# Attention scores contracted over the rank of 64, two heads side by side in two row groups of the TensorE array

## The chip, the cores and the metric

The kernel runs on one core of a Trainium2 chip. The metric is the device time of one execution in microseconds (us); the time of a kernel is the median of its runs. A profile of one more execution shows what each engine did: PE is TensorE (PEld its weight loads), ACT is ScalarE, DVE is VectorE, POOL is GpSimd, and SP (SyncE) issues most of the transfers.

## What is computed

32 sequences of 256 tokens with 128 features go through two transformer layers with a layer norm behind each part. This case is about the first attention, which has 16 heads of rank 64:

```
xq = einsum('btd,hrd->bthr', x, Q)            # Q, K: 16 x 64 x 128
xk = einsum('bud,hrd->buhr', x, K)
scores = einsum('bthr,buhr->bthu', xq, xk) / sqrt(128)
attn = softmax(scores, axis=3)
out = einsum('bthu,bud,hde->bte', attn, x, VO)    # VO: 16 x 128 x 128
x = layernorm(x + out)
```

Behind it come a mixture of 64 experts (8 per token, 64 places per expert over the whole input, so that the places are full after the first sequences) with a shared expert, a linear attention with 16 heads of 8, and a feed-forward network of width 512 with three hidden layers. All of it is float32.

## The kernel before

**Precision.** Most products are made of float32r operands, which TensorE multiplies in one pass. A value `v` is split into `vh`, a rounded copy that ACT writes, and `vl = v - vh`, which DVE or POOL writes. `three` (L528) issues the three products high x high, high x low and low x high into one sum. The weighting of the values (`weigh`, L616) takes plain float32 operands; each such product stands in the trace as two loads and two matmuls.

**Attention of one sequence.** At the start the kernel computes `A = Q^T K` for each head, a 128x128 matrix (L541), once for all sequences, and splits it (`Ah`, `Al`). The scores of a head are then `x A x^T`. Heads go in eight pairs `p`. For a pair:
- `y` (L545) forms `Y = A x` of both heads, six matmuls of 256 columns; ACT copies it to `yh` (`y_high`, L899), DVE makes `yl` (`y_low`, L1133).
- `guard` (L555) forms rough scores (high x high only) with the query token on the partitions, for one half `tc` of the tokens and both heads at a time, in the bank `G`; DVE reduces them to the negated row maximum `negm` (`row_max`, L1139). There are two such steps in a pair.
- `scores` (L564) forms the exact scores with the key token on the partitions, three matmuls of 512 columns (two heads of 256 queries) for each half `uc` of the keys, in the bank `S[uc]`. The contraction is over the 128 features.
- `minus_max` (L576) adds the negated maximum to both banks, eight bfloat16 matmuls of 128 columns against an identity.
- ACT takes the exponential (`exponentials`, L913), one bank at a time.
- `weigh` (L604) multiplies with `V`, which has a column of ones for the denominator; the banks `O[0]` and `O[1]` hold a head each, and DVE adds the normalised result to `acc` (`combine`, L1146 and L1151).

`V = x VO` is made in eight pieces of 512 columns for each sequence (`v_piece`, L587).

**Order of the work.** Nothing is planned by a program: each engine runs a list of instructions written out by hand, and semaphores (`Signal`, `wait`) tie the lists together. `interleave` (L90) walks through 18 positions: 0 is "start", then "scores" and "values" take turns for the eight pairs, 17 is "end". At each position the attention of sequence `a` is issued, and in the call `between()` a part of the middle of sequence `a-1` (`mid`: router, experts, linear attention) and of the last network of sequence `a-2` (`ffn`). So three sequences are under way, and one period of the loop finishes one sequence. On PE the position's attention comes first and `between()` last; on ACT and DVE `between()` comes first. The experts run in sequences 0 to 3 only; there the value of a flag skips them afterwards.

All eight banks of PSUM are taken: `Y`, `G`, `S[0]`, `S[1]`, `O[0]`, `O[1]`, `M` for `mid`, `F` for `ffn`.

## Time and profile before

| | |
|---|---|
| median of 3 runs | 2315.61 us (2315.4 to 2316.78) |
| span of the profiled execution | 2315.5 us |
| PE busy | 2246.0 us, 17386 matmuls |
| DVE busy | 1556.8 us |
| ACT busy | 1381.2 us |
| POOL busy | 709.6 us |
| matmuls of the scores (L572 to L574), of the guard (L561) | 1536 and 1024 |
| one sequence in the steady loop | 60.33 us |

The profiled execution's span and the median differ by 0.1 us, so that sums can be made against either. A matmul's duration includes the way through the array, which overlaps with the matmuls behind it; what one costs in a row of them is the distance from start to start, and this is read from the timeline. Idle time of an engine matters only where PE waits for it.

### The profile page before, as it was taken

To read this page: it belongs to the slowest core of one execution; us is meant where nothing else is said; L and a number is where in the kernel's file an instruction comes from. 1 tells how busy PE (TensorE), PEld (TensorE's weight loads), DVE (VectorE), ACT (ScalarE), POOL (GpSimd) and SP (SyncE) were. 2 spreads that over 40 slices of the span, in tenths; PEclk is the share of its full clock that TensorE was granted. 3 is DMA by queue.
4 is the path that set the end of the run, shared out by engine and by line. 5 is a ranking of instruction groups with operands and counts; after the bars stand their busy time and mean duration, and the time that the engine had idled before them with its cause. 6 is when DMAs were issued, how large, how long until landed. Compare 5 with 4: busy or idle time off the path is not lost.

```text
span 2315.5 us, 55153 instructions
## 1 busy us (share of the span) xinstructions
PE 2246.0 (97%) x17386; PEld 2069.5 (89%) x17387; DVE 1556.8 (67%) x5213; ACT 1381.2 (60%) x2926; POOL 709.6 (31%) x989
## 2 busy tenths in 40 slices
PE   8899999999999999999999999999999999999975
PEld 7798998989999999999999999999999999999974
DVE  5576767677766676666766766666666766776651
ACT  4465656565666666666666666666666666666643
POOL 3142424333232232322223232222332223233223
PEclk9899999999999999999999999999999999999986
DMA  3140403123000000000000000000000000000000
GB/s 105 48 121 21 142 13 111 56 72 98 7 7 7 7 5 7 7 7 7 7 7 7 7 7 7 4 5 7 7 7 7 7 7 7 7 7 7 3 4 5
DMA packets 53732, 56.51 MB, mean 24 GB/s; under 512 B 5841, under 2 KB 51633, under 8 KB 53553
## 3 DMA queue, kind: packets, MB, share of 16 engines
q1 hardware_dynamic: 44464, 43.26, 6.4%
q10 hardware_dynamic: 9216, 12.59, 1.8%
q8 instruction: 30, 0.49, 0.1%
q14 instruction: 22, 0.17, 0.0%
HBM read 51.63 MB, written 4.19 MB: 24 GB/s over the span
## 4 chain that ended last, share of the span: by engine, by line
PE 92%; issue 4%; POOL 2%; DVE 1%; ACT 1%; DMA 0%; POOLq 0%; SPq 0%; DVEq 0%; ACTq 0%
PE O L616 19%; PE G L561 5%; PE S L572 5%; PE F L842 5%; PE S L573 5%; PE S L583 5%; PE S L574 5%; PE F L845 5%; PE M L699 4%; PE Y L530 3%; PE Y L532 3%; PE Y L531 3%; PE S L530 2%; PE S L531 2%; PE S L532 2%
## 5 line engine op out<-in xcount | busy, mean ns | idle before, releaser
L1139 DVE TENSOR_REDUCE negm<-G 128x2 bf16<-128x512 f32 x512 | 351.7, 687 | 288.8 <-PE G L561 283.2
L616 PE MATMUL O<-V,Ex 128*128 128x129 f32 x4096 | 500.5, 275 | 0.1
L616 PEld LDWEIGHTS O<-V,Ex 128*128 128x128 f32 x4096 | 478.8, 192 | 0.3 <-issue 0.3
L913 ACT ACTIVATE Ex<-S 128x512 f32<-128x512 f32 x512 | 277.3, 593 | 196.5 <-PE S L583 195.9
L1151 DVE SCALAR_TENSOR_TENSOR acc<-O,rden,acc 128x128 f32<-128x128 f32 x960 | 292.7, 347 | 17.1
L899 ACT ACTIVATE yh<-Y 128x512 fp32r<-128x512 f32 x256 | 152.3, 595 | 153.2 <-PE Y L532 140.8
L444 POOL TENSOR_TENSOR a2l<-FF,a2h 128x512 fp32r<-128x512 f32 x128 | 162.7, 1283 | 228.5 <-ACT a2h L1078 223.9
L572 PE MATMUL S<-yh,xh 128*128 128x512 f32 x512 | 211.9, 414 | 0.0
L1055 ACT ACTIVATE FF<-F,sh 128x256 f32<-128x256 f32 x248 | 104.0, 471 | 175.4 <-PE F L845 175.0
L561 PE MATMUL G<-xh,yh 128*128 128x256 f32 x1024 | 207.9, 285 | 0.3 <-DVE negm L1139 0.3
L1133 DVE TENSOR_TENSOR yl<-Y,yh 128x512 fp32r<-128x512 f32 x256 | 175.9, 687 | 47.6 <-ACT yh L899 47.6
L573 PE MATMUL S<-yl,xh 128*128 128x512 f32 x512 | 201.7, 394 | 0.0
L574 PE MATMUL S<-yh,xl 128*128 128x512 f32 x512 | 201.0, 393 | 0.0
L561 PEld LDWEIGHTS G<-xh,yh 128*128 128x128 f32 x1024 | 175.8, 189 | 28.1 <-issue 4.0
L444 POOL TENSOR_TENSOR a1l<-FF,a1h 128x256 fp32r<-128x256 f32 x128 | 94.2, 736 | 287.1 <-ACT a1h L1050 287.1
L583 PEld LDWEIGHTS S<-ident_bf,negm 128*128 128x128 bf16 x2048 | 115.0, 98 | 69.2 <-issue 69.2
L444 POOL TENSOR_TENSOR a1l<-wgu_in,a1h 128x384 fp32r<-128x384 f32 x128 | 129.2, 1011 | 150.3 <-ACT a1h L950 150.3
L530 PE MATMUL Y<-xh,Ah 128*128 128x256 f32 x512 | 153.3, 300 | 7.8 <-issue 7.8
L583 PE MATMUL S<-ident_bf,negm 128*128 128x128 bf16 x2048 | 158.8, 220 | 0.0
L532 PE MATMUL Y<-xh,Al 128*128 128x256 f32 x512 | 145.3, 284 | 0.0
L531 PE MATMUL Y<-xl,Ah 128*128 128x256 f32 x512 | 144.9, 283 | 0.0
L438 POOL TENSOR_TENSOR veps<-mv,ln_eps 128x2 f32<-128x2 f32 x128 | 25.2, 197 | 379.7 <-DVE mv L1163 379.7
(275 smaller groups left out, 5771.2 us busy)
## 6 DMA issues: line engine op xcount, KB each, us to landing
wgu_in<-in_wgu SPq DMA_DIRECT2D x128, 192.0 KB, 2.3
wd_in<-in_wd ACTq DMA_DIRECT2D x64, 192.0 KB, 2.5
xT_in<-in_xT SPq DMA_DIRECT2D x32, 128.0 KB, 2.1
x_res<-in_x SPq DMA_DIRECT2D x32, 128.0 KB, 2.1
out<-yout SPq DMA_DIRECT2D x32, 128.0 KB, 1.8
stage_in<-in_h SPq DMA_DIRECT2D x8, 256.0 KB, 3.3
stage_in<-in_vo SPq DMA_DIRECT2D x4, 256.0 KB, 7.0
stage_in<-in_w SPq DMA_DIRECT2D x3, 256.0 KB, 2.7
```

The costliest lines, as they stand in the source:

```text
L444: nc.gpsimd.tensor_tensor(out, full, hi.bitcast(F32), ALU.subtract).then_inc(done.sem, 1)
L530: mm(out, wh, mh, start=True, stop=False)
L532: return mm(out, wl, mh, start=False, stop=True)
L561: ins = mm(G[:, j * T:(j + 1) * T], yh[:, p % 2, c:c + P], xh[:], start=True, stop=True)
L572: mm(S[uc][:], xh[:, u], yh[:, p % 2, :], start=True, stop=False)
L573: mm(S[uc][:], xh[:, u], yl[:, p % 2, :], start=False, stop=False)
L574: mm(S[uc][:], xl[:, u], yh[:, p % 2, :], start=False, stop=False)
L583: ins = mm(S[uc][:, c:c + P], negm[:, p % 2, tc, j:j + 1].to_broadcast([P, P]), ident_bf[:], start=False, stop=(j == 1 and tc == TC - 1))
L616: ins = mm(O[j][:, tc * T:tc * T + D + 1], Ex[:, p % 2, uc, c:c + P], V[:, uc, h, :], start=(uc == 0), stop=(uc == TC - 1))
L913: act_do(Ex[:, p % 2, uc, :], S[uc][:], ACT.Exp, scale=SCALE).then_inc(ex_sb.sem, 1)
L1139: v.tensor_reduce(negm[:, p % 2, tc, :], G[:].rearrange("p (j u) -> p j u", j=2), AX.X, ALU.max, negate=True).then_inc(negm_sb.sem, 1)
L1151: ins = v.scalar_tensor_tensor(out=acc[:, tc, :], in0=o[:, tc, 0:D], scalar=rden[:, h % 2, tc:tc + 1], in1=(x_res if h == 0 else acc)[:, t ...
```

## The change

`A = Q^T K` is not formed any more. The host lays `Q` and `K` out as 16 matrices of 128x128 (for each pair of heads the 64 rows of `Q` of both heads, then the 64 rows of `K` of both), and the kernel splits these into `Ah` and `Al`, straight from the tile they are loaded into. `y` now forms `[q | k]` of the pair: the first 256 columns are the queries, the second 256 the keys, with head 0 in partitions 0 to 63 and head 1 in partitions 64 to 127. Its six matmuls keep their shape.

`scores` and `guard` contract over 64 partitions: each head's matmul uses one half of the rows of the array (a row group) and writes a bank of its own. `scores` issues twelve matmuls of 256 columns, the two heads taking turns, where six of 512 stood; `S[j]` now holds a head instead of a half of the keys. `guard` is one step per pair, four matmuls of 256 columns that take turns between the banks `G` and `Y`. Since `Y` holds rough scores for a while, `y` of a later pair waits until DVE has reduced them. `minus_max` comes behind both, four matmuls of 256 columns. `weigh` is split by head, with `y` between its halves, and the exponentials go by head. The pieces 6 and 7 of `V` move from the first "values" to the "start". The constant `LATE` no longer moves work on DVE, only on ACT.

```diff
+            def half(j):
+                return slice(j * R, (j + 1) * R)
 
             def y(a, p):
 
-                wait(pe, yl_sb, a, p)
+                if p == 0:
+                    wait(pe, negm_sb, a, 0)
+                elif p == 1:
+                    wait(pe, yl_sb, a, 1)
+                else:
+                    wait(pe, negm_sb, a, 2 * p - 1)
                 if isinstance(a, int) and a == 0 and p % 2 == 0:
                     pe.wait_ge(al_sb.sem, p // 2 + 1)
-                for j in range(2):
-                    w = slice((2 * p + j) * D, (2 * p + j + 1) * D)
-                    ins = three(Y[:, j * T:(j + 1) * T], Ah[:, w], Al[:, w], xh[:], xl[:])
+                for n in range(2):
+                    w = slice((2 * p + n) * P, (2 * p + n + 1) * P)
+                    ins = three(Y[:, n * T:(n + 1) * T], Ah[:, w], Al[:, w], xh[:], xl[:])
                 ins.then_inc(y_ps.sem, 1)
 
-            def guard(a, p, tc):
+            def guard(a, p):
 
                 wait(pe, yh_sb, a, p + 1)
-                wait(pe, negm_sb, a, 2 * p + tc)
-                for j in range(2):
-                    c = j * T + tc * P
-                    ins = mm(G[:, j * T:(j + 1) * T], yh[:, p % 2, c:c + P], xh[:], start=True, stop=True)
+                wait(pe, negm_sb, a, 2 * p)
+                wait(pe, yl_sb, a, 2 if p == 0 else p + 1)
+                for tc in range(TC):
+                    for j in range(2):
+                        ins = mm((G, Y)[j][:, tc * T:(tc + 1) * T], yh[half(j), p % 2, tc * P:(tc + 1) * P],
+                                 yh[half(j), p % 2, T:2 * T], start=(tc == 0), stop=(tc == TC - 1),
+                                 skip_group_check=True)
                 ins.then_inc(g_ps.sem, 1)
 
-            def scores(a, p, uc):
+            def scores(a, p):
 
                 wait(pe, yl_sb, a, p + 1)
                 if p == 0:
-                    wait(pe, v_sb, a, 5 + uc)
+                    wait(pe, v_sb, a, 6)
                 else:
-                    wait(pe, ex_sb, a, 2 * p + uc - 1)
-                u = slice(uc * P, (uc + 1) * P)
-                mm(S[uc][:], xh[:, u], yh[:, p % 2, :], start=True, stop=False)
-                mm(S[uc][:], xh[:, u], yl[:, p % 2, :], start=False, stop=False)
-                mm(S[uc][:], xl[:, u], yh[:, p % 2, :], start=False, stop=False)
-
-            def minus_max(a, p, uc):
-
-                if uc == 0:
-                    wait(pe, negm_sb, a, 2 * p + 2)
+                    wait(pe, ex_sb, a, 2 * p)
+                for uc in range(TC):
+                    u = slice(T + uc * P, T + (uc + 1) * P)
+                    for n, (k, q) in enumerate(((yh, yh), (yh, yl), (yl, yh))):
+                        for j in range(2):
+                            mm(S[j][:, uc * T:(uc + 1) * T], k[half(j), p % 2, u], q[half(j), p % 2, 0:T],
+                               start=(uc == 0 and n == 0), stop=False, skip_group_check=True)
+
+            def minus_max(a, p):
+
+                wait(pe, negm_sb, a, 2 * p + 2)
                 for j in range(2):
+                    by_key = S[j][:].rearrange("p (u t) -> p u t", u=TC)
                     for tc in range(TC):
-                        c = j * T + tc * P
-                        ins = mm(S[uc][:, c:c + P], negm[:, p % 2, tc, j:j + 1].to_broadcast([P, P]), ident_bf[:],
-                                 start=False, stop=(j == 1 and tc == TC - 1))
-                ins.then_inc(s_ps.sem, 1)
+                        ins = mm(by_key[:, :, tc * P:(tc + 1) * P], negm[:, p % 2, tc, j:j + 1].to_broadcast([P, P]),
+                                 ident_bf[:].unsqueeze(1).to_broadcast([P, TC, P]), start=False, stop=(tc == TC - 1),
+                                 skip_group_check=True)
+                    ins.then_inc(s_ps.sem, 1)
 
...
@@ -623,30 +629,27 @@
                     y(a, 0)
                     for n in range(4):
                         v_piece(a, n)
-                    guard(a, 0, 0)
                     y(a, 1)
                     for n in range(4, 6):
                         v_piece(a, n)
-                    guard(a, 0, 1)
+                    guard(a, 0)
+                    for n in range(6, 8):
+                        v_piece(a, n)
                 elif part == "scores":
-                    scores(a, p, 0)
+                    scores(a, p)
                     if p + 1 < HP:
-                        guard(a, p + 1, 0)
-                    scores(a, p, 1)
-                    minus_max(a, p, 0)
-                    minus_max(a, p, 1)
+                        guard(a, p + 1)
+                    minus_max(a, p)
                 elif part == "values":
+                    if p > 0:
+                        weigh(a, 2 * p - 2)
                     if p + 2 < HP:
                         y(a, p + 2)
-                    if p + 1 < HP:
-                        guard(a, p + 1, 1)
-                    if p == 0:
-                        v_piece(a, 6)
-                        v_piece(a, 7)
-                    else:
-                        weigh(a, p - 1)
+                    if p > 0:
+                        weigh(a, 2 * p - 1)
                 else:
-                    weigh(a, HP - 1)
+                    weigh(a, H - 2)
+                    weigh(a, H - 1)
...
+            act.wait_ge(xT_ld.sem, 16)
+            act_do(xh[:], xT_in[:], ACT.Copy).then_inc(xh_sb.sem, 1)
             for n in range(4):
-                act.wait_ge(a_ps.sem, n + 1)
-                act_do(Ah[:, n * 512:(n + 1) * 512], (M, F, O[0], O[1])[n][:], ACT.Copy).then_inc(ah_sb.sem, 1)
-                if n == 0:
-                    act.wait_ge(xT_ld.sem, 16)
-                    act_do(xh[:], xT_in[:], ACT.Copy).then_inc(xh_sb.sem, 1)
+                w = slice(n * PIECE, (n + 1) * PIECE)
+                act.wait_ge(qk_ld[n].sem, 16)
+                act_do(Ah[:, w], qk_in[:, w], ACT.Copy).then_inc(ah_sb.sem, 1)
...
 
             def exponentials(a, p):
-                for uc in range(TC):
-                    wait(act, s_ps, a, 2 * p + uc + 1)
-                    wait(act, av_ps, a, 2 * p - 2)
-                    act_do(Ex[:, p % 2, uc, :], S[uc][:], ACT.Exp, scale=SCALE).then_inc(ex_sb.sem, 1)
+                for j in range(2):
+                    wait(act, s_ps, a, 2 * p + j + 1)
+                    wait(act, av_ps, a, 2 * p + j - 3)
...
-            def row_max(a, p, tc):
-                wait(dve, g_ps, a, 2 * p + tc + 1)
+            def row_max(a, p):
+
+                wait(dve, g_ps, a, p + 1)
                 wait(dve, s_ps, a, 2 * p - 2)
-                v.tensor_reduce(negm[:, p % 2, tc, :], G[:].rearrange("p (j u) -> p j u", j=2), AX.X, ALU.max,
-                                negate=True).then_inc(negm_sb.sem, 1)
+                for j in (1, 0):
+                    v.tensor_reduce(negm[:, p % 2, :, j], (G, Y)[j][:].rearrange("p (t u) -> p t u", t=TC), AX.X,
+                                    ALU.max, negate=True).then_inc(negm_sb.sem, 1)
 
...
+                        row_max(a, p + 1)
                 elif part == "values":
                     between()
-                    if p + 1 < HP:
-                        row_max(a, p + 1, 1)
-                    if p + 2 < HP and p != LATE:
+                    if p > 0:
+                        combine(a, 2 * p - 2)
+                    if p + 2 < HP:
                         y_low(a, p + 2)
-                    if p >= 1:
-                        combine(a, 2 * p - 2)
-                        if p > 1:
-                            combine(a, 2 * p - 1)
-                    if p == LATE:
-                        y_low(a, p + 2)
+                    if p > 0:
+                        combine(a, 2 * p - 1)
...
```

Two places on PE show the move. The first is the scores of one pair in the fill of the pipeline (the third pair of the first sequence), before the change: `S0` and `S1` are the two banks of scores, `G` the bank of the guard.

```order
L572 MATMUL S0<-yh,xh 128x512 [waits ex_sb,yl_sb]
L573 MATMUL S0<-yl,xh 128x512
L574 MATMUL S0<-yh,xl 128x512
L561 MATMUL G<-xh,yh 128x256 [waits negm_sb,yh_sb]
L561 MATMUL G<-xh,yh 128x256
L572 MATMUL S1<-yh,xh 128x512 [waits ex_sb,yl_sb]
L573 MATMUL S1<-yl,xh 128x512
L574 MATMUL S1<-yh,xl 128x512
L583 MATMUL S0<-ident_bf,negm 128x128 [waits negm_sb]
L583 MATMUL S0<-ident_bf,negm 128x128 x3
L583 MATMUL S1<-ident_bf,negm 128x128 x4
```

And the scores of the same pair in the changed kernel; `guard` (four matmuls) and `minus_max` (four) follow.

```order
L580 MATMUL S0<-yh 128x256 [waits ex_sb,yl_sb]
L580 MATMUL S1<-yh 128x256
L580 MATMUL S0<-yl,yh 128x256
L580 MATMUL S1<-yl,yh 128x256
L580 MATMUL S0<-yh,yl 128x256
L580 MATMUL S1<-yh,yl 128x256
L580 MATMUL S0<-yh 128x256
L580 MATMUL S1<-yh 128x256
L580 MATMUL S0<-yl,yh 128x256
L580 MATMUL S1<-yl,yh 128x256
L580 MATMUL S0<-yh,yl 128x256
L580 MATMUL S1<-yh,yl 128x256
```

Six matmuls of 512 columns have become twelve of 256 that take turns between the banks, and the guard no longer stands between them. The second place is the "values" part of that pair. Before, on PE (`O0` and `O1` are the banks of the two heads):

```order
L530 MATMUL Y<-xh,Ah 128x256 [waits al_sb,yl_sb]
L531 MATMUL Y<-xl,Ah 128x256
L532 MATMUL Y<-xh,Al 128x256
L530 MATMUL Y<-xh,Ah 128x256
L531 MATMUL Y<-xl,Ah 128x256
L532 MATMUL Y<-xh,Al 128x256
L561 MATMUL G<-xh,yh 128x256 [waits negm_sb,yh_sb]
L561 MATMUL G<-xh,yh 128x256
L616 MATMUL O0<-V,Ex 128x129 [waits comb,ex_sb]
L616 MATMUL O0<-V,Ex 128x129 x3
L616 MATMUL O1<-V,Ex 128x129 [waits comb]
L616 MATMUL O1<-V,Ex 128x129 x3
```

The same part of the pair before it in the changed kernel, again on PE:

```order
L622 MATMUL O0<-V,Ex 128x129 [waits v_sb,ex_sb]
L622 MATMUL O0<-V,Ex 128x129 x3
L531 MATMUL Y<-xh,Ah 128x256 [waits negm_sb]
L532 MATMUL Y<-xl,Ah 128x256
L533 MATMUL Y<-xh,Al 128x256
L531 MATMUL Y<-xh,Ah 128x256
L532 MATMUL Y<-xl,Ah 128x256
L533 MATMUL Y<-xh,Al 128x256
L622 MATMUL O1<-V,Ex 128x129 [waits v_sb,ex_sb]
L622 MATMUL O1<-V,Ex 128x129 x3
```

The second guard step has gone from here, `y` stands between the two heads' weightings, and it waits for a row maximum (`negm_sb`) and not for `yl`.

## Rows read from the trace of the kernel before

**Rows 1.** The page: busy time of the engines, and the chain by engine.

```profile
PE 2246.0 (97%) x17386; PEld 2069.5 (89%) x17387; DVE 1556.8 (67%) x5213; ACT 1381.2 (60%) x2926; POOL 709.6 (31%) x989
...
PE 92%; issue 4%; POOL 2%; DVE 1%; ACT 1%; DMA 0%; POOLq 0%; SPq 0%; DVEq 0%; ACTq 0%
```

**Rows 2.** Busy time by windows, one steady period: window, length, engines, clock, DMA.

```profile
1513.66:1573.99 60.33, 60.33 (x486) 55.61 (x483) 41.69 (x137) 37.35 (x76) 17.58 (x27) 1.00 0.02 7
```

**Rows 3.** Timeline of PE, one pair's scores: start, length (us), engine, line, operation.

```profile
1523.98 0.40 PE L572 MATMUL S<-yh,xh 128*128 128x512 f32 x1
...
1524.68 0.40 PE L561 MATMUL G<-xh,yh 128*128 128x256 f32 x2
1524.92 0.40 PE L572 MATMUL S<-yh,xh 128*128 128x512 f32 x1
...
1525.62 0.62 PE L583 MATMUL S<-ident_bf,negm 128*128 128x128 bf16 x8
1526.05 0.37 PE L842 MATMUL F<-a1h,h1h 128*128 128x256 f32 x1
1526.25 0.28 PE L845 MATMUL F<-a1l,h1h 128*128 128x256 f32 x1
1526.37 0.28 PE L842 MATMUL F<-a1h,h1h 128*128 128x256 f32 x1
```

**Rows 4.** The page, costliest groups: weight loads, mean ns of one.

```profile
L616 PEld LDWEIGHTS O<-V,Ex 128*128 128x128 f32 x4096 | 478.8, 192 | 0.3 <-issue 0.3
...
L561 PEld LDWEIGHTS G<-xh,yh 128*128 128x128 f32 x1024 | 175.8, 189 | 28.1 <-issue 4.0
...
L583 PEld LDWEIGHTS S<-ident_bf,negm 128*128 128x128 bf16 x2048 | 115.0, 98 | 69.2 <-issue 69.2
```

**Rows 5.** Timeline of PE, plain float32 products of 64 and 129 columns.

```profile
1513.66 0.61 PE L735 MATMUL M<-rw,x1T 128*128 128x64 f32 x4
1514.08 0.37 PE L817 MATMUL F<-x3h,w1h 128*128 128x256 f32 x1
...
1521.72 1.95 PE L616 MATMUL O<-V,Ex 128*128 128x129 f32 x16
1523.42 0.36 PE L817 MATMUL F<-x3h,w1h 128*128 128x256 f32 x1
1523.62 0.29 PE L818 MATMUL F<-x3l,w1h 128*128 128x256 f32 x1
```

**Rows 6.** Timeline of PE at the program's start, at the lower clock.

```profile
8.52 2.07 PE L541 MATMUL M<-FF,Ex 64*128 64x128 f32 x8 [8.52 <-DMA FF<-in_k]
...
12.09 3.62 PE L541 MATMUL O<-FF,Ex 64*128 64x128 f32 x16
15.64 0.58 PE L530 MATMUL Y<-xh,Ah 128*128 128x256 f32 x1
16.02 0.41 PE L531 MATMUL Y<-xl,Ah 128*128 128x256 f32 x1
```

**Rows 7.** The page, costliest groups: the row maxima on DVE.

```profile
L1139 DVE TENSOR_REDUCE negm<-G 128x2 bf16<-128x512 f32 x512 | 351.7, 687 | 288.8 <-PE G L561 283.2
```

**Rows 8.** Timeline of ACT behind the second hidden layer.

```profile
1544.52 0.84 ACT L1055 ACTIVATE FF<-F,sh 128x256 f32<-128x256 f32 x2 [1.23 <-PE F L845]
...
1552.11 0.42 ACT L1042 ACTIVATE qe<-qmin 128x256 f32<-128x256 f32 x1
```

**Rows 9.** Timeline of POOL behind it.

```profile
1552.60 0.73 POOL L483 TENSOR_TENSOR qf<-qmax,qe 128x256 f32<-128x256 f32 x1 [2.27 <-ACT qe L1042]
1553.29 2.54 POOL L444 TENSOR_TENSOR a2l<-FF,a2h 128x512 fp32r<-128x512 f32 x2
```

**Rows 10.** Timeline of PE over the same stage.

```profile
1544.20 0.28 PE L845 MATMUL F<-a2l,h2h 128*128 128x256 f32 x1
...
1555.54 0.36 PE L854 MATMUL F<-a2h,w3h 128*128 128x256 f32 x1
1556.10 0.28 PE L854 MATMUL F<-a2h,w3h 128*128 128x256 f32 x1
```

More of the change, by code:

```diff
@@ L313, in build @@
         const_sb, half_sb, ones_sb = sig("const_sb"), sig("half_sb"), sig("ones_sb")
-        small_ld, qk_ld = sig("small_ld"), sig("qk_ld")
+        small_ld = sig("small_ld")
+        qk_ld = [sig(f"qk_ld{i}") for i in range(4)]
         vo_ld = [sig(f"vo_ld{i}") for i in range(4)]
@@ L602, in v_piece, with weigh @@
                 three((S + O)[n % 4][:], xh[:, u], xl[:, u], VOh[:, w], VOl[:, w]).then_inc(v_ps.sem, 1)
-            def weigh(a, p):
-                wait(pe, ex_sb, a, 2 * p + 2)
+            def weigh(a, h):
+                p, j = h // 2, h % 2
+                wait(pe, ex_sb, a, h + 1)
                 if p == 0:
                     wait(pe, v_sb, a, 8)
-                for j in range(2):
-                    h = 2 * p + j
-                    if h >= 2:
-                        wait(pe, comb, a, h - 1)
-                    for tc in range(TC):
-                        c = j * T + tc * P
-                        for uc in range(TC):
-                            ins = mm(O[j][:, tc * T:tc * T + D + 1], Ex[:, p % 2, uc, c:c + P], V[:, uc, h, :],
-                                     start=(uc == 0), stop=(uc == TC - 1))
-                    ins.then_inc(av_ps.sem, 1)
+                else:
+                    wait(pe, comb, a, h - 1)
+                for tc in range(TC):
+                    for uc in range(TC):
+                        c = uc * T + tc * P
+                        ins = mm(O[j][:, tc * T:tc * T + D + 1], Ex[:, p % 2, j, c:c + P], V[:, uc, h, :],
+                                 start=(uc == 0), stop=(uc == TC - 1))
+                ins.then_inc(av_ps.sem, 1)
             def attention(part, a, p, more, between):
@@ L921, in attention @@
                     y_high(a, 1)
-                    for n in range(4, 6):
+                    for n in range(4, 8):
                         v_copy(a, n)
@@ L1400, in by_feature @@
         return s.reshape(-1, 128).T
+    qk = np.stack([g["L0_attn_Q"], g["L0_attn_K"]]).reshape(2, heads // 2, 2 * rank, d)
     wqkv = g["L1_attn_Wqkv"]
```

46 lines of the change are left out of this document (16 added, 30 removed).

## Prediction

> **What bounds the kernel now.** I read the page first: PE is busy for 97% of the span and holds 92% of the chain that ended last, while DVE has 67% and ACT 60% [rows 1]. Then one steady period by windows: 60.33 us long, PE busy for all 60.33 of it at a granted clock of 1.00, the 2.4 GHz level; DVE 41.69, ACT 37.35, POOL 17.58 [rows 2]. So in the loop the time is the sum of the distances between PE's starts, and a microsecond saved on PE is a microsecond of the period until another engine is late. The waits agree: of the row maxima it is DVE that waits for the guard, 283.2 us over the span [rows 7], not PE for DVE.
>
> Next the timeline, since the distances count and not the durations. Three score matmuls of 512 columns take 0.70 us (1523.98 to 1524.68), two guard matmuls 0.24, the other three score matmuls 0.70 (to 1525.62), the eight of `minus_max` 0.43 (to 1526.05) [rows 3]. For a pair that is 1.40 + 0.48 + 0.43 us, the guard having two such steps. A matmul of 256 columns costs 0.12 (1526.25 to 1526.37); the first one behind another kind of operand costs 0.20, so a change of kind costs 0.08 [rows 3, 5].
>
> **The change, part by part.** There are 8 pairs in each of 32 sequences, 256 in all.
>
> *Scores and guard.* Six matmuls of 512 columns become twelve of 256, and four of the guard stay four, all over 64 rows. If two heads stream side by side, the sixteen cost eight turns. The trace holds no two row groups at once, so I bound a turn from both sides: 0.12, the price of one matmul of 256 columns [rows 3], if they overlap fully; 0.24 if not at all. Then scores and guard cost 0.96 to 1.92 instead of 1.88. I take 0.12 a turn, the row that it is nearest to when both halves do work: saved 0.92 us a pair. What speaks against it are the weight loads. The change doubles those of the scores from six to twelve. A load of four-byte operands lasts 189 to 192 ns, one of bfloat16 98 [rows 4], and products that are short show what it costs in a stream: four of 64 columns take 0.42 us, 0.105 each, and sixteen of 129 columns 1.70 us, 0.106 each [rows 5]. Twice the columns, the same price: there the load sets the pace. Overlap of the matmuls alone is then worth nothing; the loads of the two halves must overlap as well. That is the first rival.
>
> On this the Trainium skill has two things to say. "TensorE: Matmul & The Clock Gate", section "LDWEIGHTS (loading the stationary operand)", gives a load's time by its columns, however few rows it fills, as columns over 1.2 GHz; by that figure sixteen loads one after another are an estimated 1.71 us and nearly nothing is gained. In its part on packing small matmuls ("Measured speedup vs the span model") four row groups of 32 rows ran 3.07 times as fast as one after the other; by that the estimate for a turn lies some way above the 0.12, and the rest of the sum does not use it.
>
> *`minus_max`.* Four bfloat16 matmuls of 256 columns at 0.12 instead of eight of 128 in 0.43: 0.48, so 0.05 more.
>
> *Row groups in and out.* Once a pair PE goes from 128 rows to 64 and once back. The only such step in the trace is at the start, at the lower clock (1.2 GHz; 256 columns take 0.21 us there): the last product over 64 rows starts at 15.29 (12.09 + 3.62 less its own 0.42) and the first over 128 at 15.64, 0.35 instead of 0.21 [rows 6]. That is 0.14 more, and the kind of operand changes there too. At the upper clock half of it is 0.07. From below, 0 to 0.08 as for a change of kind; from above an emptied array: a matmul of 256 columns lasts 0.28 where the next may start after 0.12 [rows 3, 10], 0.16 left, and its load of 0.19 [rows 4] can't run ahead, 0.35. I take 0.10 each, 0.20 a pair, near the row of the start, and keep 0 and 0.35.
>
> *Order in "values".* `weigh`, `y`, `weigh` instead of `y`, guard, `weigh`: one more change from plain float32 to float32r, 0.08 a pair [rows 5].
>
> *New waits.* `y` of pair p+2 waits for the first reduction of pair p+1, since both use the bank `Y`. Behind it on PE stand the second half of `weigh` and `between()`, and ACT's `yh` waits for it. Between the guard and that `y` PE has `minus_max` (0.48), `between()` and four products of `weigh` (eight loads and matmuls, 0.85); a reduction lasts 0.69 us [rows 7], and DVE has 18.6 us of idle time in the period [rows 2]. I cost it at nothing; if DVE is late by the work of its `between()`, it is a few tenths. The reductions remain two per pair of 512 elements, ACT's copies and exponentials keep their number and size.
>
> *What is late next.* Behind the second hidden layer ACT works without a gap from 1544.52 to 1552.53 [rows 8], then POOL: `qf` at 1552.60, and the two low halves of the last hidden layer from 1553.29 to 1555.83 [rows 9]. PE wants the first of them at 1555.54 and the second at 1556.10 [rows 10], 1.0 and 0.3 us after they are there. In this stage, 11.3 us from 1544.20, PE will be about two pairs' savings (1.2 us) quicker, and ACT and POOL will not. So PE waits for about 1 us in each period (bounds 0 and 2.5), 31 us over 31 periods.
>
> *Start.* The sixteen products of `A` and their copies out of PSUM go; the first `y` stood at 15.64, and PE's first matmul at 8.52 had waited for the whole of `Q` and `K` [rows 6]. Now a quarter of them is enough for it. But the splits of `VO` on DVE stay in front of `V`: I take 5 us (0 to 9).
>
> *Sum.* Per pair: -0.92 + 0.05 + 0.20 + 0.08 = -0.59 us; times 256 = -151. With +31 and -5 from the 2315.5 of the profiled execution: 2190.5 us. The median of the runs is 0.1 higher, which changes nothing: **2190 us**. With its own bounds: switches at 0 and no stall 2315.5 - 202 - 5 = 2108; a turn of 0.15 instead of 0.12 gives back 61, 2251; so 2110 to 2270.
>
> **The rivals.**
>
> *Loads one after another (slower).* The place is the stream of scores and guard, the price 0.106 us for each of sixteen loads [rows 5], 1.70 instead of 1.88; it decides from the point where a turn costs more than 0.195, at which the saving (1.88 - 8 turns) no longer pays 0.33 for the rest. Then a pair changes by -0.18 + 0.05 + 0.20 + 0.08 = +0.15, and the time is 2315.5 + 38 - 5 = 2348 us (2318 with nearly free switches, 2405 with 0.12 a load). For it: the equal price of 64 and 129 columns [rows 5]. Against it: the two heads' weights lie on different partitions and go to different rows, so neither needs the other's path. This is also the case in which the change doesn't do what it says.
>
> *Switches empty the array.* Turns overlap, but each step between 128 and 64 rows costs 0.35: a pair changes by -0.92 + 0.05 + 0.70 + 0.08 = -0.09, and the time is 2315.5 - 23 - 5 = 2288 us, with no stall left. For it: nothing in the trace excludes it; against it: the step at the start cost 0.14 at half the clock [rows 6]. The Trainium skill speaks for it: "TensorEngine Tiling (Array Packing)", section "Key Properties", says that a change of the tiling mode drains the engine. No row at the upper clock shows that step.
>
> *Another engine takes over.* Turns overlap, but with PE 4.7 us quicker ACT, POOL and DVE are late in more places than one: the gapless stretch of ACT [rows 8], the new wait of `y`, `scores` that now needs both exponentials. With 3 us of waits in each period instead of 1: 2190 + 62 = 2252 us. For it: rows 8 to 10. Against it: DVE is at 69% and ACT at 62% of the period [rows 2], which would be 75% and 66%.
>
> **How the numbers follow.** Chances: forecast 0.50, loads one after another 0.23, switches 0.12, another engine 0.15. The likeliest gives the 2190, its own range is 2110 to 2270. The whole range leaves out the upper part of the slower rival (0.12) and a little at the lower end: 2115 to 2350. What a measurement of this kernel can tell from no change is about 0.2%, 5 us. Faster: all of the forecast and of the third rival, most of the second (0.10), a trace of the first: 0.76. Same 0.03, slower 0.21.
>
> **What would show it.** In the timeline after: two `L580` matmuls starting within some 0.01 to 0.03 us of each other and the next two 0.12 behind them, twelve in about 0.7 us. If starts are evenly 0.11 to 0.12 apart, the first rival is true. The first `L580` behind `between()` and the first `L589` behind the guard show the switches: 0.2 from the start before is right, 0.4 and more is the second rival. A steady period of 56.6 us (60.33 - 4.7 + 1.0) with waits of PE at `w3` for POOL's `a2l`; waits of 3 us are the third. The prediction is wrong if the period is over 58.7 or under 54.8.

## The result, and the profile after

| | before | after |
|---|---|---|
| median, four runs each on one chip | 2315.72 us (2315.4 to 2316.78) | 2249.63 us (2249.41 to 2250.31) |
| span of the profiled execution | 2315.5 us | 2248.6 us |
| one steady period | 60.33 us | 58.47 us |

The ratio is 0.9715, with a 95% interval of 0.9701 to 0.9728: faster by 66 us. The forecast was 2190, its range 2115 to 2350, so that the sign and the range held, and the number was too low by 60.

The page of the kernel after: busy time and share of the span of each engine, and the chain by engine, as in [rows 1].

```profile
PE 2119.9 (94%) x17867; PEld 1930.5 (86%) x17867; DVE 1567.8 (70%) x5213; ACT 1383.4 (62%) x2926; POOL 709.1 (32%) x989
...
PE 72%; ACT 10%; issue 6%; POOL 6%; DVE 5%; DMA 0%; POOLq 0%; ACTq 0%; SPq 0%; DVEq 0%
```

One steady period of after by windows, in the columns of [rows 2]:

```profile
1530.73:1589.20 58.47, 56.60 (x501) 51.51 (x499) 42.01 (x138) 37.38 (x75) 17.54 (x27) 1.00 0.02 7
```

PE has 1.87 us of idle time in the period, where it had none, and 72% of the chain instead of 92%. The other engines' work is what it was. So the loop has two parts now: PE's own starts, and waits.

PE's own part is seen in the timeline of PE of after, from the last products of a piece of the feed-forward network over scores and guard to the next piece (start, length, engine, line, operation; "x2" is two instructions of one kind):

```profile
1532.53 0.28 PE L533 MATMUL Y<-xh,Al 128*128 128x256 f32 x1
1533.77 0.39 PE L820 MATMUL F<-x3h,w1h 128*128 128x256 f32 x1 [0.96 <-DVE FF L1336]
...
1534.24 0.28 PE L821 MATMUL F<-x3l,w2h 128*128 128x256 f32 x1
1534.45 0.39 PE L580 MATMUL S<-yh 64*128 64x256 f32 x2
1534.67 0.28 PE L580 MATMUL S<-yl,yh 64*128 64x256 f32 x2
1534.79 0.28 PE L580 MATMUL S<-yh,yl 64*128 64x256 f32 x2
...
1535.26 0.28 PE L564 MATMUL Y<-yh 64*128 64x256 f32 x1
1535.27 0.28 PE L564 MATMUL G<-yh 64*128 64x256 f32 x1
...
1535.59 0.61 PE L589 MATMUL S<-ident_bf,negm 128*128 128x256 bf16 x4
1535.96 0.36 PE L531 MATMUL M<-x1h,wsguh 128*96 128x256 f32 x1
```

A group of two lasts as long as one matmul of 256 columns, 0.28, so its two heads start together; the next pair stands 0.12 behind. That is two matmuls in one turn. Scores and guard take 1.14 us (1534.45 to 1535.59) where they took 1.88 [rows 3]. The step from 128 rows to 64 is 0.21 from start to start (1534.24 to 1534.45) instead of 0.12, the turn behind it 0.22 instead of 0.12, and the step back again 0.21. `minus_max` takes 0.37 (to 1535.96) instead of 0.43, when a float32r product follows.

The weight loads of after, same place, same columns:

```profile
1534.44 0.19 PEld L580 LDWEIGHTS S<-yh 64*128 64x128 f32 x2
1534.55 0.19 PEld L580 LDWEIGHTS S<-yl,yh 64*128 64x128 f32 x2
```

Here too two last as long as one does [rows 4]: the loads of the two row groups run beside each other.

The waits of PE in after (what it waited for: us in total, times, longest), those that come back in every sequence:

```profile
PE F L820 <- DVE FF L1336: 29.7, 31, 1.0
...
PE F L857 <- POOL a2l L445: 12.0, 32, 2.9
PE G L564 <- DVE yl L1134: 8.3, 32, 0.6
PE S L580 <- ACT Ex L916: 6.4, 30, 0.2
```

The third and the fourth line are both of one place, the scores of the sixth pair and the guard behind them (in the period before this one at 1504.14 and 1505.35 us). The longest is a place that the forecast doesn't name. L820 (L816 before) is the first hidden layer, piece 1 of a sequence, at position 2; piece 0 is at position 1, and both use the bank `F`. Piece 1 can start when DVE has read piece 0. DVE in after, at that place:

```profile
1530.39 0.69 DVE L1142 TENSOR_REDUCE negm<-Y 128x2 bf16<-128x512 f32 x1 [1.77 <-PE Y L564]
1531.00 0.68 DVE L1142 TENSOR_REDUCE negm<-G 128x2 bf16<-128x512 f32 x1
...
1532.79 0.41 DVE L1334 SCALAR_TENSOR_TENSOR ft<-fth,F 128x256 f32<-128x256 f32 x1
1533.23 0.48 DVE L1336 SCALAR_TENSOR_TENSOR FF<-F,s12half,ft 128x256 f32<-128x256 f32 x1
```

DVE is done with `F` at 1533.71; PE had nothing to do since 1532.65, a distance of 1.24 between starts where 0.12 would do. Between the two pieces of the feed-forward network PE had `y(2)`, a guard step and two pieces of `V` before, 0.71 + 0.24 + 1.38 us; now it has `y(2)` alone. The way from PE over ACT (`fth`, L1068) and DVE back to PE takes 1.83 us, from 1531.94, where PE is through with piece 0, to 1533.77. The 2.33 us of before cover that, the 0.71 of after don't. The cover is gone mainly because the change also moved `V` pieces 6 and 7 from the position "values" of pair 0 to "start".

### The profile page after: what moved, and what is told of

Its sections match the earlier page's. It is cut to its first block, busy times and chain, and to the rows that moved or that the text cites. A ratio compares the mean times of both kernels' runs of the same rounds, so it can differ in the third digit from the quotient of the medians.

```text
span 2248.6 us, 55887 instructions
## 1 busy us (share of the span) xinstructions
PE 2119.9 (94%) x17867; PEld 1930.5 (86%) x17867; DVE 1567.8 (70%) x5213; ACT 1383.4 (62%) x2926; POOL 709.1 (32%) x989
## 4 chain that ended last, share of the span: by engine, by line
PE 72%; ACT 10%; issue 6%; POOL 6%; DVE 5%; DMA 0%; POOLq 0%; ACTq 0%; SPq 0%; DVEq 0%
PE O L622 15%; PE S L580 7%; PE F L845 5%; PE F L848 5%; PE M L702 4%; POOL a2l L445 4%; PE S L589 4%; ACT Ex L916 3%; PE Y L531 2%; PE S L531 2%; PE S L532 2%; PE S L533 2%; PE Y L532 2%; PE Y L533 2%; PE O L531 2%
## 5 line engine op out<-in xcount | busy, mean ns | idle before, releaser
L622 PE MATMUL O<-V,Ex 128*128 128x129 f32 x4096 | 529.5, 276 | 1.7 <-issue 1.6
L622 PEld LDWEIGHTS O<-V,Ex 128*128 128x128 f32 x4096 | 491.7, 191 | 6.2 <-issue 4.0
L1142 DVE TENSOR_REDUCE negm<-Y 128x2 bf16<-128x512 f32 x256 | 176.8, 691 | 191.7 <-PE Y L564 186.6
L580 PE MATMUL S<-yh 64*128 64x256 f32 x1024 | 171.7, 329 | 6.4 <-ACT Ex L916 6.4
L1142 DVE TENSOR_REDUCE negm<-G 128x2 bf16<-128x512 f32 x256 | 174.6, 682 | 0.0
L531 PE MATMUL Y<-xh,Ah 128*128 128x256 f32 x512 | 160.5, 314 | 12.2 <-DVE xl L1122 6.6
L1149 DVE RECIPROCAL rden<-O 128x2 f32<-128x2 f32 x512 | 82.1, 160 | 109.4 <-PE O L622 106.6
L589 PE MATMUL S<-ident_bf,negm 128*128 128x256 bf16 x1024 | 156.5, 275 | 0.0
L580 PE MATMUL S<-yh,yl 64*128 64x256 f32 x1024 | 146.1, 278 | 0.0
L580 PE MATMUL S<-yl,yh 64*128 64x256 f32 x1024 | 145.9, 278 | 0.0
L580 PEld LDWEIGHTS S<-yh 64*128 64x128 f32 x1024 | 97.9, 184 | 44.0 <-issue 22.4
```

Of the source, the lines that this page charges most:

```text
L531: mm(out, wh, mh, start=True, stop=False)
L580: mm(S[j][:, uc * T:(uc + 1) * T], k[half(j), p % 2, u], q[half(j), p % 2, 0:T], start=(uc == 0 and n == 0), stop=False, skip_group_check= ...
L589: ins = mm(by_key[:, :, tc * P:(tc + 1) * P], negm[:, p % 2, tc, j:j + 1].to_broadcast([P, P]), ident_bf[:].unsqueeze(1).to_broadcast([P, ...
L622: ins = mm(O[j][:, tc * T:tc * T + D + 1], Ex[:, p % 2, j, c:c + P], V[:, uc, h, :], start=(uc == 0), stop=(uc == TC - 1))
L1142: v.tensor_reduce(negm[:, p % 2, :, j], (G, Y)[j][:].rearrange("p (t u) -> p t u", t=TC), AX.X, ALU.max, negate=True).then_inc(negm_sb.sem, 1)
```

## The experiments

Ten kernels ran. Where not said otherwise each is the kernel after with the edit shown, and its period is that of a sequence whose clock stayed at the upper level. Where a time stands without a range, the kernel ran once. The median of before beside these runs was 2315.7 to 2317.7 us.

**What the row groups do.** The first kernel keeps all tile shapes, but both heads read row group 0 (head 1 gets head 0's operands, so its scores are left out); the second lets both read all 128 rows (the scores are then sums over both heads).

```
-  ... k[half(j), p % 2, u], q[half(j), p % 2, 0:T]     # and the same in guard
+  ... k[half(0), p % 2, u], q[half(0), p % 2, 0:T]     # one row group
+  ... k[:, p % 2, u], q[:, p % 2, 0:T]                 # all rows
```

One row group:

> Scores and guard of both heads read partitions 0 to 63, so that all sixteen matmuls of a pair use the same row group (head 1 is computed from head 0's operands). Number, width, banks and order are unchanged. Theory (the gain comes from two row groups streaming side by side): a pair now needs sixteen turns of 0.12 us instead of eight, 0.95 us more, some 7.4 us a period, of which up to 1 us disappears in the waits: 2400 to 2425 us. Rival (a matmul over 64 rows is cheaper by itself, or the gain is from the new order): no change from 2249 us. Starts should be evenly 0.12 apart by the theory, in pairs by the rival.

All rows:

> Scores and guard contract over all 128 partitions, sixteen matmuls of 256 columns as before, but PE never leaves the 128 rows (both heads get the sum of both heads' scores). Theory: sixteen turns as with the same group, but without the two steps in and out of the row groups, which the profile puts at 0.28 us a pair together: about 2.2 us a period less than the kernel with the same group, 2330 to 2355 us. Rival (the step costs next to nothing and the 0.28 is read wrongly): the same time as the kernel with the same group, 2400 or more. Rival (a step costs 0.35 each): 2290 to 2310.

Measured: 2391.24 us, period 64.8, and 2304.31 us, period 62.6. PE with one row group, then with all rows:

```profile
1505.47 0.50 PE L580 MATMUL S<-yh 64*128 64x256 f32 x2
1505.82 0.40 PE L580 MATMUL S<-yl,yh 64*128 64x256 f32 x2
...
1507.58 0.50 PE L589 MATMUL S<-ident_bf,negm 128*128 128x256 bf16 x3
```

```profile
1502.27 0.28 PE L848 MATMUL F<-a2l,h2h 128*128 128x256 f32 x1
1502.38 0.40 PE L580 MATMUL S<-yh 128*128 128x256 f32 x2
1502.62 0.40 PE L580 MATMUL S<-yl,yh 128*128 128x256 f32 x2
...
1504.30 0.50 PE L589 MATMUL S<-ident_bf,negm 128*128 128x256 bf16 x3
```

In both, two matmuls last 0.40 and take 0.24: one after the other, 0.12 each. Two things follow. The gain is the overlap of the two row groups: with one group scores and guard take 2.11 us a pair instead of 1.14, eight times 0.97 = 7.8 a period; the period grows by 6.33. Of the other 1.4 some 1.0 are waits that after has and the slower loop does not (0.4 for `yl`, 0.4 and 0.2 for POOL), against 0.3 more at L820; the rest has no line. And the step in and out costs 64.8 - 62.6 = 2.2 us a period. A period has nine visits and not eight, since the first guard of a sequence stands by itself between two pieces of `V`; in two of them, there and at the scores of the sixth pair, PE waits in both kernels and the way in is hidden. Nine times the three distances above (0.09 + 0.10 + 0.09), less two ways in of 0.09, are 2.3. With all rows the first `L580` starts 0.11 behind the matmul ahead of it.

The two times themselves must not be set beside the others. The stage of the experts is run only until the places are full, and with other scores that is so one sequence earlier. PE at the fourth and fifth sequence's product with the router's weights, in after and then with all rows:

```profile
460.73 0.56 PE L738 MATMUL M<-rw,x1T 128*128 128x64 f32 x4
...
595.28 0.56 PE L738 MATMUL M<-rw,x1T 128*128 128x64 f32 x4
```

```profile
474.61 0.56 PE L738 MATMUL M<-rw,x1T 128*128 128x64 f32 x4
...
537.18 0.56 PE L738 MATMUL M<-rw,x1T 128*128 128x64 f32 x4
```

This stretch lasts 134.6 us in after and 62.6 here, 64.8 with one row group: some 72 us less of work that has nothing to do with the row groups. Without that gift the times would be at least 2376 and 2461, over both of my forecasts and not under them. Per period my forecast for one row group was right (7.4 less up to 1; measured 6.3), but 6.4 by 31 is 198 us over 2249, and the range that I gave, 2400 to 2425, did not follow from it. With one row group the clock also fell for a while in six periods (67.8, 67.8 and 66.3 us, twice).

The second kernel also weighs on the wait at L820:

```profile
PE F L820 <- DVE FF L1336: 40.5, 31, 1.3
```

Its loop is longer than that of before, and the wait is larger than in after. So it does not come from a loop that has become too short for DVE.

**The order of the two heads.**

```
-  for uc in range(TC): ... for n, (k, q) in ...: for j in range(2): mm(...)
+  for j in range(2): for uc in range(TC): ... for n, (k, q) in ...: mm(...)
```

> The twelve score matmuls of a pair are issued head by head: six of head 0, then six of head 1, in the same two row groups and banks; the guard still takes turns. Theory (matmuls start in the order of issue, so only neighbours in different row groups overlap): the last of head 0 runs beside the first of head 1 and the rest alone, eleven turns instead of six, 0.6 us a pair, 4.8 us a period, up to 2 of it hidden in waits: 2335 to 2400 us. Rival (PE takes the other group's matmuls ahead): 2250 us.

Measured: 2316.11 us, period 60.4 (in two periods the clock fell, 61.9). PE at scores and guard:

```profile
1591.69 0.38 PE L580 MATMUL S<-yh 64*128 64x256 f32 x1
1591.92 0.28 PE L580 MATMUL S<-yl,yh 64*128 64x256 f32 x1
1592.04 0.28 PE L580 MATMUL S<-yh,yl 64*128 64x256 f32 x1
1592.04 0.39 PE L580 MATMUL S<-yh 64*128 64x256 f32 x2
1592.27 0.29 PE L580 MATMUL S<-yl,yh 64*128 64x256 f32 x2
...
1592.51 0.28 PE L564 MATMUL G<-yh 64*128 64x256 f32 x1
...
1592.86 0.40 PE L564 MATMUL Y<-yh 64*128 64x256 f32 x2
1593.19 0.50 PE L589 MATMUL S<-ident_bf,negm 128*128 128x256 bf16 x3
```

Both theories missed. Head 0's six matmuls stand first in the program, and if each matmul had to wait for the starts of all ahead of it, head 1's first could not start before head 0's sixth. It starts at 1592.04, beside head 0's third. It overtakes three. All 256 pairs of the trace have this order. But it does not start beside head 0's first, as it would if PE looked as far ahead as it liked. The block takes 1.50 us instead of 1.14. On the order the Trainium skill ("TensorE: Matmul & The Clock Gate", section "The mechanism") says that matmuls are strictly in program order in start and end; this trace has starts out of it between two row groups. Whether three is a fixed number these rows can't tell. The alternation of the heads in the code is worth 66 us, as much as the whole gain over before.

**One visit to the row groups or two.**

```
                     scores(a, p)
+                    minus_max(a, p)
                     if p + 1 < HP:
                         guard(a, p + 1)
-                    minus_max(a, p)
```

> The subtraction of the maximum stands between scores and guard, so that PE enters the row groups twice in each pair with a guard behind it. Theory (a step in and out costs 0.28 us together): 7 pairs, 2.0 us a period, 60 us in all, less what waits take up: 2285 to 2312 us. Rival (each step empties the array, 0.35 each): 4.9 us a period, about 2400 us. Rival (steps are free): 2250 us.

Measured: 2339.08 us. The undisturbed periods last 60.4 us, 1.93 more, which over the seven pairs with a guard is the forecast 0.28 each; that this is in part luck is seen below. But two of three periods last 61.9. One of these, in windows (the columns of [rows 2]; the clock is the third number from the end), and what PE had waited for in the first window:

```profile
1096.60:1099.75 3.15, 1.63 (x17) 1.36 (x18) 2.34 (x8) 1.85 (x5) 0.00 (x0) 1.00 0.00 0
1099.75:1103.10 3.35, 3.35 (x18) 2.59 (x17) 1.85 (x4) 1.17 (x3) 1.11 (x2) 0.50 0.00 0
```

```profile
1098.12 0.39 PE L820 MATMUL F<-x3h,w1h 128*128 128x256 f32 x1 [1.60 <-DVE FF L1336]
```

The wait at L820 has grown to 1.6 us, PE is busy for 1.63 of 3.15, and behind it the granted clock is 0.50, the 1.2 GHz level, for 3.35 us. This costs 1.5 a period: 31 periods by 1.93 and two thirds of them by 1.5 are 91 us, measured were 89. Neither theory had it.

**The wait at L820.** `V` pieces 6 and 7 go back to the position "values" of pair 0, between `y(2)` and the next piece of the feed-forward network, in the lists of PE and of ACT (ACT likewise):

```
                     guard(a, 0)
-                    for n in range(6, 8):
-                        v_piece(a, n)
 ...
                         y(a, p + 2)
+                    if p == 0:
+                        v_piece(a, 6)
+                        v_piece(a, 7)
```

> Pieces 6 and 7 of V go back from the start of a sequence to the first values part, on PE and ACT, behind y, where the kernel before had them. All else is as in the changed kernel. Theory (the largest wait in a period, 1.0 us of PE at L820 for DVE's first hidden product in bank F, is there because these pieces no longer stand between the first and the second product of the last network): that wait goes, 1.0 to 1.4 us a period, 30 to 45 us in all: 2205 to 2220 us. Rival (the wait is there because the whole loop is shorter and ACT and DVE are too busy): it moves to another place and the time stays within 5 us of 2249.

Measured: 2213.98 us (2213.2 to 2215.69), ratio to before 0.9552 with an interval of 0.9536 to 0.9568. A period in windows:

```profile
1505.93:1563.23 57.30, 56.46 (x501) 51.35 (x499) 42.04 (x138) 37.38 (x75) 17.56 (x27) 1.00 0.02 7
```

The wait for DVE at this line is 0.7 us in all. The period is 1.2 shorter and the kernel 36 us faster than after (38 us by the two ratios to before): the move of the pieces was more than half of what the forecast was off by.

The converse: the kernel before, with nothing changed but this move (pieces 6 and 7 to "start").

> The kernel before with one part of the change alone: pieces 6 and 7 of V at the start of a sequence, behind the guard. No row groups, nothing else. Theory (this move lays the first and the second product of the last network, which share bank F, side by side, so that PE waits for DVE's result): about 1.1 us a period even at the old length of the loop, 35 us in all: 2340 to 2355 us, with PE waiting at L817 for L1340. Rival (the wait comes from the loop being shorter): no change, 2316 us.

Measured: 2349.74 us (2346.74 to 2351.63), ratio to before 1.0139 with an interval of 1.0124 to 1.0155; period 61.4. The waits and the timeline of PE:

```profile
PE F L816 <- DVE FF L1336: 25.0, 31, 0.8
```

```profile
981.25 0.40 PE L561 MATMUL G<-xh,yh 128*128 128x256 f32 x2
982.45 0.39 PE L816 MATMUL F<-x3h,w1h 128*128 128x256 f32 x1 [0.81 <-DVE FF L1336]
```

Without any row group the same wait appears, a little shorter, since a guard step of 0.24 still stands between the two pieces. The move alone costs 32 us there, against 2317.27 of before beside it, and 36 to 38 in after. The rival (the loop of before has the time to hide it) is out.

Do the two causes add, or does the one hide the other? Two visits, with the pieces back:

> The subtraction between scores and guard, as in the kernel with two visits, but with pieces 6 and 7 of V put back, so that the wait of 1.6 us before L820 is gone. In the kernel with two visits two periods of three were 61.9 us and the others 60.4, and the granted clock fell for 3.4 us behind that wait. Theory (a second visit costs 0.28 us a pair, 2.0 a period, and the rest of the 90 us was the clock, which fell because PE had waited): every period is the 57.3 us of the kernel with the pieces put back plus 2.0, and the clock stays up: 2270 to 2280 us. Rival (the clock falls because of the many steps between row groups): periods of two lengths again, 2300 us. Rival (a visit costs 0.40): 2303 us with even periods.

Measured: 2270.57 us (2267.19 and 2273.95), ratio to before 0.9799 with an interval of 0.9764 to 0.9834. Without the falls of the clock they add: 57 us over the kernel with the pieces back, where the second visit had cost 89 over after. Every steady period is 59.0 or 59.1, none longer; a period's clock in windows:

```profile
953.26:1012.34 59.08, 58.56 (x501) 51.63 (x499) 42.24 (x137) 37.69 (x76) 17.52 (x27) 1.00 0.02 7
```

So with the long wait gone the clock stays up in the steady loop. The period is 1.8 us longer, 0.25 a pair. But the visit itself costs more. PE behind the second pair's scores, whose first matmul starts at 1370.63:

```profile
1371.54 0.61 PE L589 MATMUL S<-ident_bf,negm 128*128 128x256 bf16 x4
1372.08 0.38 PE L564 MATMUL G<-yh 64*128 64x256 f32 x1
...
1372.31 0.28 PE L564 MATMUL G<-yh 64*128 64x256 f32 x1
...
1372.52 0.36 PE L531 MATMUL M<-x1h,wsguh 128*96 128x256 f32 x1
```

From the first score matmul to the product behind (L531) these are 1.89 us; in the kernel with the pieces back and one visit it is 1.52 (1509.65 to 1511.17). The second visit costs 0.37 here. The period shows less, because PE's waits for `yl` behind the sixth pair's scores and for POOL's `a2l` in w3 no longer come back in every sequence, though 0.2 for DVE at L821 has.

**The position of `y`.** The forecast had cost the new wait of `y` for the first reduction at nothing, because half of `weigh` stands ahead of it. Here `y` stands ahead of both halves:

```
                 elif part == "values":
-                    if p > 0:
-                        weigh(a, 2 * p - 2)
                     if p + 2 < HP:
                         y(a, p + 2)
                     if p > 0:
+                        weigh(a, 2 * p - 2)
+                    if p > 0:
                         weigh(a, 2 * p - 1)
```

> In the values part y comes before both halves of the weighting, so one change from plain float32 to float32r goes (0.08 us, six times a period, 15 us in all), but the wait of y for the first row maximum loses its cover. Theory: in the parts where between() issues little on PE (pairs 3 and 5) y waits up to 0.5 us; the two cancel: 2240 to 2260 us. Rival (the split alone costs what the profile shows, and the row maximum is never late): 2234 us. Rival (the wait is late in most pairs): over 2270 us.

Measured: 2275.51 us, period 59.1. My range ended at 2260; the rival, `y` late in most pairs, had the time. PE's waits for the row maximum:

```profile
PE Y L531 <- DVE negm L1142: 12.9, 35, 1.2
```

In after this wait is not among those that come back in every sequence. 35 times is about once a sequence and not in most pairs, so the rival's picture is not right either. A period set beside one of after, by the starts, puts the loss where the theory had it: 0.44 us at the values of pair 3, where `y` waits, and 0.25 at those of pair 5; 0.18 more is a wait for DVE at L845, and the wait for POOL in w3 is 0.25 shorter. Together 0.6 to 0.7 a period, 19 us in the 27 behind the experts; 4 more are lost in the start. What failed is the gain that was to cancel it. `y` and both halves of `weigh` take 2.42 us in one piece (1376.20 to 1378.62) and 2.41 in after, where `y` stands between the halves (1361.84 to 1364.25): the split costs nothing.

**The wait for POOL.** From the kernel with the pieces back, the two low halves of the last hidden layer go one position earlier in POOL's list.

```
-                elif pos == 12:
+                elif pos == 11:
```

> The kernel with the pieces of V put back, and on POOL the low halves of the last hidden layer one position earlier, in front of qf, in a stretch in which POOL waits for ACT. Theory (PE's wait in w3 for the second low half, 0.4 us a period, is a matter of POOL's order): 13 us less than with the pieces alone, 2198 to 2204 us. Rival (ACT's gapless stretch sets it, whatever POOL does): 2214 us; if qf is now late for the linear attention, 2214 to 2225.

Measured: 2194.96 us (2193.77 to 2199.29), ratio to before 0.9479 with an interval of 0.9466 to 0.9492. Faster than forecast by 3 to 9 us. The second low half is no longer waited for in the steady loop; of the 19 us the 27 steady periods hold 14. A period:

```profile
926.32:983.07 56.75, 56.18 (x501) 51.31 (x499) 41.00 (x138) 37.40 (x75) 17.52 (x27) 1.00 0.03 7
```

On top of that, `y(1)` behind three pieces of `V` instead of four (PE's and ACT's lists), so that `yl(1)` is ready earlier for the first guard:

```
-                    for n in range(4):
+                    for n in range(3):
                         v_piece(a, n)
                     y(a, 1)
-                    for n in range(4, 6):
+                    for n in range(3, 6):
```

> As the one with POOL's move, and y of the second pair one piece of V earlier (on PE and ACT), so that yl is ready when the first guard comes. Theory (the first guard of a sequence waits about 0.3 us for yl of the second pair because ACT copies late): 6 to 9 us less again, 2190 to 2198 us. Rival (DVE's layer norm work in front of yl sets it): 2200 us, no change.

Measured: 2192.78 us (2192.11 to 2196.19), ratio to before 0.9468 with an interval of 0.9455 to 0.9481. The runs of the two kernels overlap, so that this last step's 2 us can't be told from nothing. The traces show the theory at its place, though: the first guard's first matmul starts 0.32 us behind the product ahead of it and not 0.51, and the period went from 56.75 to 56.56. That is 5 us over the steady periods, and 3 of them are lost again in the start and the end of these two executions. The wait for `yl` that stands in the list of waits (7.2 us in 30 before, 7.1 in 30 here) is another one, behind the sixth pair's scores. These two kernels are the fastest seen, 55 to 57 us below after and 122 to 124 below the runs of before beside them.

## Why the forecast was right in kind and off by 60 us

*Turns of 0.12 for two matmuls.* Right, and shown from two sides: by the starts in after, and by the period of 64.8 with one row group. The rival of loads one after another (0.106 each) is refuted by the loads themselves, which overlap too. What the equal price of 64 and 129 columns [rows 5] means for two row groups stays open: no run has products so short in two of them.

*Row groups in and out.* Taken at 0.20 a pair, measured 0.28, and nine times a period instead of eight; a second visit, with a float32r product behind it, cost 0.37. The step at the start of the program at half the clock [rows 6] was a fair guide. The rival of 0.70 a pair is refuted. The Trainium skill ("TensorEngine Tiling (Array Packing)", section "Key Properties") says that a change of mode drains the engine. Here the first matmul over 64 rows starts 0.21 behind one that lasts 0.28, so before that one's end, as the trace has it; but the way in, 0.09 and 0.10, is together a little more than the 0.16 that a matmul lasts beyond the start of the next [rows 3], so these rows don't exclude a drain. The load of 0.19 is not paid on top.

*`minus_max`.* Taken at 0.05 more, measured 0.06 less where a float32r product follows without a wait (0.37 to its start, instead of 0.43), which is so in three of the eight pairs, and 0.01 less where a plain float32 one follows (0.45 instead of 0.46).

*Change of operand kind in "values".* Taken at 0.08 a pair, measured at nothing. In before `y`, guard and `weigh` take 2.67 us (1400.10 to 1402.77), less 0.24 for the guard 2.43; in after `weigh`, `y`, `weigh` take 2.41. The forecast read the 0.20 between the first and the second matmul behind a change of kind, and not that the first one starts only 0.03 us behind the last plain product (in after 1362.62, 1362.65, 1362.86): 0.24 for both, as without a change. `y` also stands between the halves in five pairs only.

*Sum on PE.* A pair with a guard behind its scores: -0.74 for the block with its exit and first turn, +0.09 for the entry, 0 to -0.06 for `minus_max`, nothing for the change of kind, so -0.65 to -0.71 us, where the forecast had -0.59. The ninth visit takes back 0.28 a period. By the period, with the waits below, it is (60.33 - 58.47 + 2.8) / 8 = 0.58 a pair. The mechanism was right. That the sum was right to 0.01 is luck: the steps were taken too low, `minus_max` and the change of kind too high.

*New wait of `y`.* Taken at nothing, and in after it is nothing in the loop. The kernel with `y` first shows that only the half of `weigh` ahead of it makes it so.

*What is late next: the step that failed.* The forecast says: "So PE waits for about 1 us in each period (bounds 0 and 2.5), 31 us over 31 periods." Counted from start to start (a wait also costs the overlap with the matmul ahead), the period has about 2.8, over the upper bound: 1.1 at L820, 0.4 at L857 for POOL's `a2l`, 0.4 at the guard behind the sixth pair's scores for `yl` and 0.3 at these scores for the exponential, 0.2 at the first guard, 0.2 at the first product of the feed-forward network, the rest in small distances beside these places. The difference, 1.8 by 31 = 56 us, takes 2190 to 2246, which is the measured time but for 4. The wait for POOL that was named, and was to be the whole 1 us, was there with 0.4; moving its work one position earlier gave 19 us back. The largest wait was left out. The forecast followed ACT and POOL through the stage in which PE would be quicker, and did not ask of the instructions that the diff moves, `V` pieces 6 and 7, for whom they had been cover. The two experiments on this move show it: 36 us in after, 32 in before.

*The rivals.* "Another engine takes over", 2252 us, met the time within 3 us and the waits too (3 us a period; measured 2.8). Of its three places the stretch of ACT and POOL and the scores' wait for the exponentials were there, with 0.4 and 0.3 us; the new wait of `y` was not. Its cause did not hold for the largest part, so that it met the time by luck: with the pieces back the loop is shorter still (57.3 us), and the wait at L820 is gone. It holds for the rest, the waits for POOL, DVE and ACT of a few tenths each.

*Start.* Taken at -5 us, measured at -7.4: the first sequence's product with the router's weights (L738, L735 before) stands at 75.40 us in after and at 82.77 in before. The first `y` of after stands at 6.62 instead of 15.64 [rows 6], and the splits of `VO` then hold PE as foreseen:

```profile
6.62 0.55 PE L531 MATMUL Y<-xh,Ah 128*128 128x256 f32 x1 [6.62 <-DVE xl L1122]
...
11.65 0.79 PE L531 MATMUL S<-VOh,xh 128*128 128x512 f32 x1 [3.41 <-DVE VOl L1126]
```

*From the period to the whole.* Not 31 periods are alike: in four stretches behind the start the experts run too. The sum of the distances is -7.4 for the start, -6.2 for these four (519.9 us instead of 526.1), -52.3 for the 27 behind them, and -1.1 at the end: -67, the difference of the spans. A forecast by 31 equal periods was close enough.

*What stays open.* Some 0.4 us of the period between the sum of the pairs and the period itself are not assigned to a line. The wait at L820 does not decide by itself whether the clock falls. Every fall in the steady loop of the kernels with one row group (six), with the heads one after another (two) and with two visits begins within 2.5 us behind the start at L820 that had waited, for 1.2, 1.2 and 1.6 us; but in the kernel over all rows the wait there is 1.3 and the clock never fell in 27 periods. What else it takes was not tried.

## What to carry to other kernels

Two contractions over 64 partitions that lie in different halves of the partitions cost as much as one if their matmuls alternate in the program; what is written one head after the other loses that gain, and each visit to the row groups costs about 0.3 us (0.28 and 0.37 here), so collect what can share one. When a diff moves work on a saturated engine, ask of each moved instruction whose wait it was hiding: two pieces of `V`, moved along with the change, cost 36 us, where the whole change gained 66. Once an engine that was busy all the time begins to wait, size it place by place. Small moves in the lists then pay: 36 us for the two pieces and 19 for POOL's work here.

## What was unexpected of the hardware

- The weight loads of two row groups overlap fully: two of 0.19 us within 0.19.
- PE starts a matmul of the other row group ahead of three that stand before it in the program, and not earlier.
- The first turn behind the step to 64 rows also costs 0.22 instead of 0.12. On the way out this shows only with a float32r product behind: with two visits the next one starts 0.2 later (1372.52, 1372.71), but `minus_max` goes on at 0.12.
- A wait of 1.6 us of PE, in an otherwise dense loop, was followed by 3.35 us at the 1.2 GHz level, 1.5 us of loss; in after, where the wait at the same place is 1.0, the clock was 1.00 over the whole period, and so it was over all rows with a wait of 1.3.
